# Ordering the edges of a graph layer: part by one-hot products, the rest by scatters

### What is the reference?

```python
def _L0_gnn_ref(x, edge_attr, Wl, bl, Wr, br, We, att, b_out, gamma, beta, edge_index):
    src, dst = (edge_index[0], edge_index[1])
    mean_ea = segment_sum(edge_attr, dst) / maximum(cnt, 1.0)[:, None]
    src2 = concatenate([src, loop]); dst2 = concatenate([dst, loop])
    ea2 = concatenate([edge_attr, mean_ea])
    for k in range(3):
        xl = x @ Wl[k] + bl[k]
        xr = x @ Wr[k] + br[k]
        m = leaky_relu(xl[src2] + xr[dst2] + ea2 @ We[k], SLOPE)
        alpha = _segment_softmax(m @ att[k], dst2, n)
        out = segment_sum(xl[src2] * alpha[:, None], dst2) + b_out[k]
        x = relu(layer_norm(out + x) * gamma[k] + beta[k])
    return x
```

### What does the change do?

The first 56 of the 160 columns of edges are no longer scattered. For each of them VectorE builds a one-hot of the row (128 wide) and nine one-hots of the tile (176 wide), each multiplied by one field of the record: source node in two parts, target row plus one, and two attributes in three bfloat16 parts each. TensorE multiplies them in five products, which sum over all 56 columns in PSUM. ScalarE copies the sums to SBUF, and VectorE adds them to the table that POOL's other 104 columns have filled.

```diff
+BYPE = 56
+FIELDS = 9
@@ SyncE
-                        sp.wait_ge(s_scat[h], EK // 2 * 16)
+                        sp.wait_ge(s_scat[h], (EK - BYPE + 8 * (1 - h)) // 16 * 8 * 16)
@@ POOL (the copies of indices and records start at column BYPE)
-            scatter(0, False)
-            with pool.Fori(1, EK // 16) as i:
-                scatter(i, True)
+            scatter(0, False, 2)
+            with pool.Fori(1, (EK - BYPE) // 16) as i:
+                scatter(i, True, 2)
+            if (EK - BYPE) % 16:
+                scatter((EK - BYPE) // 16, True, 1)
@@ ScalarE
+                    act.wait_ge(s_pp, BYPE)
+                    for f in range(0, FIELDS, 2):
+                        n = min(2, FIELDS - f)
+                        last = act.copy(m_sum[:, f:f + n, :], bank(f // 2, n * TILES).rearrange("p (f t) -> p f t", t=TILES))
+                    last.then_inc(s_pc, 1)
@@ TensorE
                     pe.wait_ge(s_ev, NT)
+                    for c in range(BYPE):
+                        pe.wait_ge(s_pm, c + 1)
+                        for f in range(0, FIELDS, 2):
+                            n = min(2, FIELDS - f)
+                            last = mmul(bank(f // 2, n * TILES), m_pos[c % 3][0:EP, :], m_tile[c % 3][0:EP, f:f + n, :].rearrange("p f t -> p (f t)"),
+                                        start=(c == 0), stop=(c == BYPE - 1))
+                        last.then_inc(s_pp, 1)
+                    pe.wait_ge(s_pc, 1)
@@ VectorE (after some 25 small operations that fill m_iota and m_val)
+                    for c in range(BYPE):
+                        if c >= 3:
+                            dve.wait_ge(s_pp, c - 2)
+                        v.tensor_scalar(m_pos[c % 3][rows], m_iota[rows, 0:P], m_val[rows, 9, c:c + 1], None, ALU.is_equal)
+                        for f in range(FIELDS):
+                            last = v.tensor_scalar(m_tile[c % 3][rows, f, :], m_iota[rows], m_val[rows, 10, c:c + 1], m_val[rows, f, c:c + 1],
+                                                   ALU.is_equal, ALU.mult)
+                        last.then_inc(s_pm, 1)
+                    dve.wait_ge(s_pc, 1)
...
                     dve.wait_ge(s_slots, 16)
+                    do(v.tensor_copy(m_sum[:, 1, :], slots[:, 0:TILES, 0].bitcast(I32)))
+                    settle()
+                    do(v.tensor_tensor(m_sum[:, 0, :], m_sum[:, 0, :], m_sum[:, 1, :], ALU.add))
+                    for to, c in ((1, 2), (2, 3), (3, 6)):
+                        do(v.tensor_tensor(slots[:, 0:TILES, to], slots[:, 0:TILES, to], m_sum[:, c, :], ALU.add))
+                    settle()
+                    do(v.tensor_copy(slots[:, 0:TILES, 0].bitcast(I32), m_sum[:, 0, :]))
```

More of the change, by code:

```diff
@@ L211, in build @@
         r_posi, r_rowi = carve(ROf, EK).bitcast(I32), carve(ROf, EK).bitcast(I32)
+        at_free = at[0]
         r_reset, r_oh, r_inc, r_t = (carve(ROf, GE) for _ in range(4))
+        at_end = at[0]
+        at[0] = at_free
+        m_val = carve(ROf, (FIELDS + 2) * BYPE).rearrange("p (f k) -> p f k", k=BYPE)
+        m_iota = carve(ROf, TILES // 2).bitcast(BF16)
+        m_pos = [carve(ROf, P // 2).bitcast(BF16) for _ in range(3)]
+        m_tile = [carve(ROf, FIELDS * TILES // 2).bitcast(BF16).rearrange("p (f t) -> p f t", t=TILES) for _ in range(3)]
+        m_sum = carve(ROf, FIELDS * TILES).rearrange("p (f t) -> p f t", t=TILES)
+        assert at[0] <= at_end
+        at[0] = at_end
         r_rec = carve(ROf, 4 * EK)
@@ L382, in build @@
         s_pass = sem("s_pass")
+        s_pm = sem("s_pm")
+        s_pp = sem("s_pp")
+        s_pc = sem("s_pc")
         s_pool = sem("s_pool")
@@ L626, in _, with scatter @@
             pool.wait_ge(s_padst, 16)
-            def scatter(i, again):
-                for h in range(2):
+            def scatter(i, again, halves):
+                for h in range(halves):
                     if again:
@@ L631, in scatter @@
                     pool.sem_inc(s_pass, 1)
-                    pool.tensor_copy(sci[0:EP, 8 * h:8 * h + 8], r_rowi[0:EP, bass.ds(i * 16 + 8 * h, 8)]).then_inc(s_sccopy, 1)
-                    pool.tensor_copy(scr[0:EP, 32 * h:32 * h + 32], r_rec[0:EP, bass.ds(i * 64 + 32 * h, 32)]).then_inc(s_sccopy, 1)
+                    pool.tensor_copy(sci[0:EP, 8 * h:8 * h + 8], r_rowi[0:EP, bass.ds(i * 16 + (8 * h + BYPE), 8)]).then_inc(s_sccopy, 1)
+                    pool.tensor_copy(scr[0:EP, 32 * h:32 * h + 32], r_rec[0:EP, bass.ds(i * 64 + (32 * h + 4 * BYPE), 32)]).then_inc(s_sccopy, 1)
                     pool.wait_ge(s_sccopy, i * 4 + 2 * h + 2)
@@ L1525, in _ @@
                 if k == 0:
-                    dve.wait_ge(s_slots, 16)
+                    mine = slice(0, BYPE)
+                    val = lambda f: m_val[rows, f, :]
+                    rec3 = r_rec.rearrange("p (k c) -> p k c", c=4)
+                    do(v.tensor_copy(m_iota[:, 0:P], iota))
+                    do(v.tensor_scalar(m_iota[:, P:TILES], iota[:, 0:TILES - P], float(P), None, ALU.add))
+                    do(v.tensor_copy(val(9), r_li[rows, mine]))
+                    do(v.tensor_copy(val(10), r_gi[rows, mine]))
@@ new lines, in _ @@
+                    do(v.tensor_scalar(r_dst[rows, mine], r_src[rows, mine], 7, None, ALU.arith_shift_right))
+                    do(v.tensor_scalar(r_posi[rows, mine], r_src[rows, mine], 127, None, ALU.bitwise_and))
+                    do(v.tensor_scalar(val(2), rec3[rows, mine, 1], 1.0, None, ALU.add))
+                    settle()
+                    do(v.tensor_copy(val(0), r_dst[rows, mine]))
+                    do(v.tensor_copy(val(1), r_posi[rows, mine]))
+                    part, left = m_pos[0][rows, 0:BYPE], r_pos[rows, mine]
@@ new lines, in _ @@
+                    for c in range(2):
+                        src = rec3[rows, mine, 2 + c]
+                        for a3 in range(3):
+                            settle()
+                            do(v.tensor_copy(part, src))
+                            settle()
+                            do(v.tensor_copy(val(3 + 3 * c + a3), part))
+                            if a3 < 2:
+                                do(v.tensor_tensor(left, src, part, ALU.subtract))
+                                src = left
@@ new lines, in _ @@
+                    dve.wait_ge(s_pc, 1)
+                    for c in (3, 6):
+                        do(v.tensor_tensor(m_sum[:, c, :], m_sum[:, c, :], m_sum[:, c + 1, :], ALU.add))
+                    do(v.scalar_tensor_tensor(m_sum[:, 0, :], m_sum[:, 0, :], float(P), m_sum[:, 1, :], ALU.mult, ALU.add))
+                    settle()
+                    for c in (3, 6):
+                        do(v.tensor_tensor(m_sum[:, c, :], m_sum[:, c, :], m_sum[:, c + 2, :], ALU.add))
+                    dve.wait_ge(s_slots, 16)
```

### Where does the old version spend its time?

The page is one execution under the profiler, slowest core; times in us unless marked ns, Lnnn a source line. Parts: engine busy times, 40 slices in busy tenths (PEclk is TensorE's granted clock), DMA queues, the critical chain, the costliest instruction groups (busy, mean ns, idle before and its releaser), DMA issues.

```text
span 4095.0 us, 50568 instructions
## 1 busy us (share of the span) xinstructions
PE 3181.4 (78%) x12583; PEld 1771.1 (43%) x12584; DVE 2274.5 (56%) x5144; ACT 1068.7 (26%) x2453; POOL 968.2 (24%) x1360
## 2 busy tenths in 40 slices
PE   5205659996799977899928999996289974997998
PEld 2003325554355543455524444443166533664444
DVE  6107679997798876999750000005666237643233
ACT  0005524442033430244401111112166203650000
POOL 5770026551155521555410000001000000000000
PEclk9659979998899998999959999997699987997999
DMA  3010024442244431444338888863210111000000
GB/s 76 2 33 1 0 89 132 124 124 62 70 125 120 116 87 44 120 125 125 86 130 311 305 317 310 306 220 102 100 51 1 48 47 52 1 29 24 21 31 35
DMA packets 145422, 419.84 MB, mean 103 GB/s; under 512 B 19361, under 2 KB 24200, under 8 KB 144521
## 3 DMA queue, kind: packets, MB, share of 16 engines
q1 hardware_dynamic: 93385, 262.69, 17.4%
q0 software_dynamic: 51760, 152.37, 14.3%
q10 hardware_dynamic: 144, 3.28, 0.2%
HBM read 387.91 MB, written 30.19 MB: 102 GB/s over the span
## 4 chain that ended last, share of the span: by engine, by line
PE 37%; DVE 11%; issue 6%; ACT 3%; DMA 1%; POOL 1%; DVEq 0%; POOLq 0%; SPq 0%; ACTq 0%; PEldq 0%
PE PS L1152 9%; PE PS L1231 6%; PE PS L1168 5%; PE PS L1268 3%; PE PS L1275 3%; PE PS L1018 3%; DVE RO L1787 3%; ACT RB L933 2%; PE PS L1241 2%; PE PS L984 2%; DVE RB L1812 1%; DVE RO L1774 1%; DVE RO L1806 1%; PE PS L1126 1%; DVE st L1289 1%
## 5 line engine op out<-in xcount | busy, mean ns | idle before, releaser
L701 POOL DMA_INDIRECT XRT<-xl_d,idxr x423 | 418.5, 989 | 189.9 <-issue 120.8
L984 PE MATMUL PS<-XRT,RO 128*128 x1584 | 433.4, 383 | 37.3 <-DVE RW L1448 25.3
L1231 PE MATMUL PS<-RA,RB 128*128 128x257 f32 x1600 | 402.1, 396 | 59.2 <-DVE RB L1812 54.9
L1018 PE MATMUL PS<-XRT,RW 128*128 128x257 f32 x1692 | 415.1, 386 | 40.8 <-DVE RA L1485 37.5
L1231 PEld LDWEIGHTS PS<-RA,RB 128*128 128x128 f32 x1600 | 289.0, 191 | 172.0 <-DVE RB L1812 100.6
L1018 PEld LDWEIGHTS PS<-XRT,RW 128*128 128x128 f32 x1692 | 309.3, 190 | 119.3 <-issue 54.1
L1451 DVE SCALAR_TENSOR_TENSOR RW<-RW,RB 128x512 f32<-128x512 f32 x528 | 344.0, 688 | 0.0
L1448 DVE TENSOR_TENSOR RW<-PS,XRT 128x512 f32<-128x512 f32 x423 | 275.2, 685 | 17.9 <-issue 12.8
L1731 DVE TENSOR_TENSOR RA<-XRT,PS 128x512 f32<-128x512 f32 x54 | 37.1, 688 | 414.7 <-ACT XRT L870 414.7
L1485 DVE SCALAR_TENSOR_TENSOR RA<-RA,first,PS 128x514 f32 x264 | 198.0, 750 | 73.0 <-PE PS L1018 67.3
L984 PEld LDWEIGHTS PS<-XRT,RO 128*128 (+1 forms) x1584 | 146.0, 98 | 200.6 <-issue 41.9
(11 more groups left out here) (313 smaller groups left out, 4570.9 us busy)
## 6 DMA issues: line engine op xcount, KB each, us to landing
XRT<-in_L_ffn_w_down SPq DMA_DIRECT2D x27, 2048.0 KB, 12.2
RW<-in_L_ffn_w_gate SPq DMA_DIRECT2D x14, 2048.0 KB, 8.5
RW<-in_L_ffn_w_up SPq DMA_DIRECT2D x14, 2048.0 KB, 13.2
RA<-in_L_ffn_w_gate SPq DMA_DIRECT2D x13, 2048.0 KB, 8.8
RA<-in_L_ffn_w_up SPq DMA_DIRECT2D x13, 2048.0 KB, 13.6
XRT<-m_d SPq DMA_DIRECT2D x16, 640.0 KB, 9.0
RW<-in_L_ffn_W SPq DMA_DIRECT2D x16, 512.0 KB, 4.5
xl_d<-RA SPq DMA_DIRECT2D x6, 1290.0 KB, 6.3
```

What stands on the lines that cost most here:

```text
L701: pool.indirect_dma_start(ring[u % (2 * SLOTS)], None, table, bass.IndirectOffsetOnAxis(ap=index, axis=0)).then_inc(s_g[c % SLOTS], 16)
L984: mmul(b, onehots(i, t, 1), xr3f[:, bass.ds(n * (3 * D) + part * D, D)], start=(part == 0), stop=False)
L1018: last = mmul(bank(5 + half, HS), wring[:, t % 4, :], ring[t % (2 * SLOTS)][:, HS * half:HS * half + HS], start=(j == 0), stop=(j == 1))
L1231: last = mmul(bank(4 * (g % 2) + j, C + 1), wts[c % 3][:, j * P:j * P + P], hx4[:, s, h, :], start=(s == 0), stop=(s == NT - 1))
```

### What were the times without the change?

| | |
|---|---|
| median of three runs | 4095.98 us (4095.51 to 4096.78) |
| profiled execution | 4096.9 us, span 4095.0 us |
| mean granted TensorE clock | 0.907 |
| TensorE (PE) busy | 3181.4 us, 78% |
| VectorE (DVE) busy | 2274.5 us, 56% |
| ScalarE (ACT) busy | 1068.7 us, 26% |
| GpSimd (POOL) busy | 968.2 us, 24% |
| scatters of records (L637) | 160, first at 37.0 us, last at 294.4 us |

### Faster or slower?

New time over old: 0.9962, so close to no change.

The changed kernel takes 4081.40 us (median of 7 runs, 4079.03 to 4083.11) against 4096.96 us (7 runs): a ratio of 0.9962, 95% interval 0.995 to 0.9974. It is faster by 15.6 us, less than half of the 36 us predicted.

The account below looks back on a forecast made before the run. POOL's 160 scatters were taken to bound the stage; with 56 fewer, VectorE's added operations end last near 277 us instead of 301, gaining about 28 us, or 75 with better overlap. Likeliest gain 36 us: 4060 us, range 4005 to 4105.

Parts of the forecast that it names:

- What bounds the stage: Ordering stage: POOL's 160 scatters bound it while TensorE waits 193.7 us; any time the table is whole earlier moves everything behind.
- its first cast: Stage behind the table: the cast blocked for 4.43 us was to go too.
- What the scatters give: POOL's scatters, 1.58 us each: 104 instead of 160 end about 88 us earlier, near 207 us; table back near 213.
- The cost of one operation: VectorE's 176-column two-pointer operation: some 0.31 us, 0.23 overlapped; 2.2 us a column of edges, some 125 us for all 56.
- POOL beside VectorE: VectorE's one-hot loop: POOL's bias adds, 12.23 us, fall into it and may block it for half of that.
- the likeliest case: Whole kernel: gain 36 us, put between about 28 us and, if operations overlap better, nearly 75 us, nearer the first.
- The prediction's own sum for VectorE: Ordering stage: loop from 131 to about 263 us, VectorE ends last near 277 us instead of 301; gain about 28 us.
- copies and merge: Behind VectorE's loop: copies on ScalarE and the merge add 9 us.
- the preparation: VectorE's preparation for the one-hot loop, 7 us, counted in the loop's span from 131 to about 263 us.

### Why was the prediction wrong in size and right in direction?

- **What bounds the stage.** The prediction held that TensorE and VectorE wait for the ordered table of edges, and that any earlier table moves all that follows. This held here: the stage that reads the table began 10.9 us earlier, and its first cast, 4.43 us while POOL's adds ran beside it, took 0.78 us; TensorE's first product behind it came 14.7 us earlier and the kernel ended 15.6 us earlier. That all of it reached the end was luck: with 40 columns in place of 56 the table was whole 35.3 us earlier still, and the three rounds behind it lost 33.9 us of that.

- **What the scatters give.** 56 fewer were to end POOL's part near 207 us; the last started at 204.1 us. But the table was whole only at 290 us, because VectorE was then still busy for 77 us with the one-hots of its 56 columns of edges. This is the main cause of the measured time: 560 small operations, 2.28 us for a column of edges, bound the end, so that 90 us fewer of scatters gave only 15.6 us. The prediction had this right; VectorE was to end last. Two runs show it. With the multiplication by the field and its per-partition operand taken out of each tile operation the operation fell from 316 to 254 ns and the kernel from 4081.40 to 4055.36 us. With 40 columns in place of 56 the table was whole 35.3 us earlier.

- **The cost of one operation.** Predicted from other operations' rows: 0.31 us, and 2.2 us a column, with 0.23 us from one start to the next where operations overlap, which rested on no row. Measured: 0.316 us, and 2.28 us with POOL quiet, that is 0.235 us from start to start. This was right: 128 us for 56 columns instead of 125.

- **The first step that failed: POOL beside VectorE.** The prediction charged POOL's ten bias adds with about 6 us, half of their 12.2, and the scatters with nothing. The adds cost all of it: one 176-column operation took 13.1 us, until the last add was over. With the adds moved ahead of the scatters no operation took over 0.8 us and the kernel fell from 4081.40 to 4071.28 us. Beside scatters a column took 2.50 us instead of 2.28, some 6 us over about 28 columns; when the scatters ended 27 us later, the columns stayed slow for some 27 us longer. Together these are 13 us more than the prediction allowed. The Trainium skill, SBUF — State Buffer, section "Who interferes with whom", says that a VectorE operation in a two-port fast mode and a GpSimd operation hold a shared port pair for a whole instruction, and the other blocks fully. The trace agrees on the full block (13.1 us against a median of 316 ns), but here it lasted over ten adds of about 1.25 us, not one. With the adds moved ahead, where they met VectorE's longer operations, the two took turns one by one, which agrees with it: operations of 0.54 us then took up to 1.49.

- **The second step that failed: the likeliest case.** The prediction's own sum for VectorE gave an end near 277 us and a gain of 28 us. It then moved to 36 us because operations might overlap better. No row asked for that, and they did not. The measured path: loop from 136.1 to 282.6 us (128 for the columns, 12.7 for the adds, about 6 for the scatters), then 7.5 us of copies and merge until 290.1. Copies and merge were 9 us in the prediction, and the preparation, measured at 5.3, was 7; with the 3 us that the columns took more, these cancel.

- **What it did not see.** Behind the table three rounds of the graph network follow. A change of the number of instructions moves their loops within VectorE's stream, and in some places each pass of a loop begins with a standstill of about 2.5 us or more. Before, the second round had it (376.7 us, the others 361 and 362); after, the third (375.7). In this change the two cancel to half a microsecond. With 40 columns they did not: the first round took 388.6 us and the third 381.1, and the kernel 4079.37 us; 160 idle memsets on VectorE, put where it waits for its first data, set the rounds to 361.5, 361.7 and 376.2 us and the kernel to 4048.34 us. The Trainium skill, Runtime: NRT & Kernel Launch, section "Instruction fetch mechanics", says that instructions are fetched in blocks of 256, that two blocks are held, and that a taken branch to a place outside them must wait for a fetch. The runs agree: moving the loops by 160 instructions took the standstill of the first round away, it lies directly behind the branch back (2.9 us to the next instruction, 0.3 without it), and a round with it moves 32 or 33 packets on the "instruction" queue, a round without it 6 to 8. That the branch's target was no longer held is not shown by a row.

### What carries over to other kernels?

When work is moved from a slow engine to an idle one, count the receiving engine's instructions: with 560 operations of a quarter of a microsecond it is their number that is paid for, and the split should end both engines together. Look for GpSimd (POOL) work that slides beside VectorE's fast operations and place it where VectorE has time to lose; ten adds moved ahead, to where VectorE waits for TensorE, were worth 10 us here. When a change in the number of instructions moves the time of loops that it does not touch, compare pass by pass: the waits on "issue", the time behind the loop's branch, and the packets of the "instruction" queue. Then shift the stream by idle instructions before judging the change.

### What did the runs show of the hardware?

- A second per-partition operand with its multiplication cost VectorE 62 ns: 316 ns with it, 254 ns without, at 176 columns. A single multiplication over 512 columns took 487 ns by a per-partition operand and 427 by a constant.
- Ten adds of GpSimd back to back held one fast VectorE operation of 176 columns for all of their 12.2 us, and in the kernel before a cast, which took 4.43 us, until they ended. This is not so for every operation: in the kernel before a memset of 2.40 us ran beside the same adds at its usual length, and at their earlier place the adds took turns with VectorE's 512-column operations, which rose from 0.54 to 1.49 us each. What decides between holding and taking turns no run here separates.
- The scatters did not slow beside 28 columns of fast VectorE operations (median 1187 ns, at most 1554; before 1190 and 1553), while VectorE lost 0.22 us a column of ten operations.
- A loop of VectorE lost 2.5 to 3.6 us at each of the five branches back, and its round 14 to 27 us, by where it stands in the instruction stream. The waits can put this down to another engine; the time between the branch and the next instruction of the sequencer shows it.
- TensorE ran 224 products of 352 columns and 56 of 176 at a granted clock of 0.50, the lower level of 1.2 GHz, waiting for VectorE between columns; as VectorE set the pace, this cost nothing.
